# Moving the squaring and the low half of an FFN activation from ScalarE and VectorE to GpSimd in a fused mLSTM and RWKV block

**Profile.** One profiled execution on the slowest core, in us unless ns is written; L12 is line 12 of the kernel. 1 busy time (PEld: TensorE's weight loads), 2 busy tenths in 40 slices (PEclk: granted clock), 3 DMA queues, 4 the chain that ended last, 5 costly groups with the idle time before them and its releaser, 6 DMA issues.

```text
span 1718.9 us, 39419 instructions
## 1 busy us (share of the span) xinstructions
PE 1681.4 (98%) x13560; PEld 1488.0 (87%) x13560; DVE 1361.4 (79%) x3155; ACT 738.4 (43%) x1793; POOL 1012.2 (59%) x1510
## 2 busy tenths in 40 slices
PE   7899999999999999999999999999999999999996
PEld 4788889898889898889998888988888988888885
DVE  4687878888878887877888787888887888787774
ACT  3444344544434544434444434444444454434441
POOL 7166555666555666555566555656655566655555
PEclk9999999999999999999999999999999999999997
DMA  7000000000000000000000000000000000000000
GB/s 230 7 10 13 9 6 12 12 9 12 9 6 12 12 9 12 9 6 12 12 9 12 9 11 7 12 12 9 12 9 6 12 12 9 12 9 6 13 7 7
DMA packets 26378, 26.73 MB, mean 16 GB/s; under 512 B 4320, under 2 KB 22624, under 8 KB 26352
## 3 DMA queue, kind: packets, MB, share of 16 engines
q1 hardware_dynamic: 23888, 26.39, 4.8%
q10 hardware_dynamic: 2464, 0.01, 0.1%
HBM read 18.00 MB, written 8.39 MB: 15 GB/s over the span
## 4 chain that ended last, share of the span: by engine, by line
PE 89%; DVE 6%; issue 1%; POOL 0%; ACT 0%; POOLq 0%; DVEq 0%; ACTq 0%
PE ring L726 15%; PE ring L727 13%; PE ring L728 13%; PE ring L804 10%; PE ring L805 9%; PE ring L806 8%; PE num_ps L868 7%; PE num_ps L861 3%; DVE sr L1435 3%; PE sc_ps L828 2%; PE sc_ps L878 2%; PE sc_ps L815 2%; PE ring L889 2%; DVE q_dec L1452 1%; PE ring L775 1%
## 5 line engine op out<-in xcount | busy, mean ns | idle before, releaser
L1111 ACT ACTIVATE dec<-sc_ps,cols_aw 128x128 f32<-128x128 f32 x512 | 139.1, 382 | 397.4 <-PE sc_ps L815 396.0
L1184 POOL TENSOR_SCALAR_AFFINE_SELECT dec<-dec 128x1024 f32<-128x1024 f32 x64 | 70.2, 1097 | 179.1 <-ACT dec L1111 169.3
L1176 POOL TENSOR_TENSOR base<-base,xa 128x512 f32<-128x512 f32 x32 | 40.9, 1279 | 216.8 <-DVE xa L1411 216.8
L1190 POOL TENSOR_TENSOR sr<-sr,mhg_all 128x512 f32<-128x512 f32 x64 | 81.8, 1278 | 120.4 <-DVE sk L1445 120.4
L726 PE MATMUL ring<-xc_hi,wk_hi 128*128 128x256 f32 x512 | 148.0, 289 | 0.5 <-ACT q_t L1085 0.5
L727 PE MATMUL ring<-xc_lo,wk_hi 128*128 128x256 f32 x512 | 144.8, 283 | 0.0
L728 PE MATMUL ring<-xc_hi,wq_lo 128*128 128x256 f32 x512 | 144.8, 283 | 0.0
L726 PE MATMUL ring<-xc_hi,wq_hi 128*128 128x256 f32 x512 | 144.7, 283 | 0.0
L728 PE MATMUL ring<-xc_hi,wk_lo 128*128 128x256 f32 x512 | 144.7, 283 | 0.0
L727 PE MATMUL ring<-xc_lo,wq_hi 128*128 128x256 f32 x512 | 144.7, 283 | 0.0
L1441 DVE TENSOR_TENSOR sk<-ring,bs_all 128x512 f32<-128x512 f32 x64 | 44.3, 692 | 114.6 <-PE ring L806 114.6
(11 more groups left out here) (263 smaller groups left out, 5840.9 us busy)
## 6 DMA issues: line engine op xcount, KB each, us to landing
xin<-in_L_attn_x_dram SPq DMA_DIRECT2D x32, 256.0 KB, 2.8
out_dram<-base SPq DMA_DIRECT2D x64, 128.0 KB, 1.7
stage<-in_L_attn_W_q_dram SPq DMA_DIRECT2D x1, 1024.0 KB, 7.4
stage<-in_L_attn_W_k_dram SPq DMA_DIRECT2D x1, 1024.0 KB, 10.2
stage<-in_L_attn_W_v_dram SPq DMA_DIRECT2D x1, 1024.0 KB, 6.0
stage<-in_L_attn_W_o_dram SPq DMA_DIRECT2D x1, 1024.0 KB, 8.2
stage<-in_L_attn_W_skip_dram SPq DMA_DIRECT2D x1, 1024.0 KB, 10.4
ul<-in_L_attn_W_up_l_dram SPq DMA_DIRECT2D x1, 512.0 KB, 4.9
```

The source lines that it names most:

```text
L1111: ins = nc.scalar.activation(dec[:, j, i, :], sc_ps[:, j, i * T:(i + 1) * T], ACT.Exp, scale=-1.0, bias=cols_aw[:, c, hd:hd + 1])
L1184: nc.gpsimd.affine_select(out=d, in_=d, compare_op=ALU.is_ge, fill=0.0, base=0, pattern=[[0, H], [1, T]], channel_multiplier=-1).then_inc( ...
L1190: nc.gpsimd.tensor_tensor(sr[c][:], sr[c][:], mhg_all[:], ALU.mult).then_inc(gain_ready, 1)
```

**Timings so far.**

| | us |
|---|---|
| median of 3 runs | 1723.68 |
| lowest to highest | 1720.66 to 1723.97 |
| the profiled execution | 1720.66 |
| its span in the trace | 1718.9 |

**Task.**

```python
xr = mu_r * x + (1.0 - mu_r) * x_prev
xk = mu_k * x + (1.0 - mu_k) * x_prev
r = sigmoid(xr @ W_r.T)
k_act = square(relu(xk @ W_k.T))
ffn = r * (k_act @ W_v.T)
# the whole:
xn = layernorm(x)
out = x + mlstm_block(xn) + ffn(xn)
```

**Patch.** The square of the FFN activation `kact` leaves ScalarE and becomes a product on GpSimd. The low half of `kact` leaves VectorE and becomes a subtraction on GpSimd. The high half stays on ScalarE, but stands behind the eviction of q0 in its order and waits for GpSimd's square. Both GpSimd instructions stand behind the head norm of chunk 1 in GpSimd's order. The Relu that reads the bank stays where it is.

```diff
@@ ScalarE
-            def front_kact_high(kind, b, r, n):
-
-                bank, before = ring_use(kind, b, ("ffn_k", r, 0))
-                act.wait_ge(ring_emptied[bank], before + 1)
-                nc.scalar.activation(flat(kact[:]), flat(kact[:]), ACT.Square).then_inc(kact_ready, 1)
+            def front_kact_high(n):
+
                 act.wait_ge(kact_ready, n + 1)
                 nc.scalar.activation(flat(kact_halves[0][:]), flat(kact[:]), ACT.Copy).then_inc(kact_hi_ready, 1)
...
             def front_rest(kind, b, r, n):
-                front_kact_high(kind, b, r, n)
                 front_gates_low(kind, b, r, n)
                 front_gates(kind, b, r)
                 front_heads(kind, b, r, "q", 0)
+                front_kact_high(n)
                 front_exps(kind, b, r, n)
                 front_heads(kind, b, r, "q", 1)
                 front_heads(kind, b, r, "k", 0)
@@ GpSimd
+            def front_kact(kind, b, r, n):
+
+                bank, before = ring_use(kind, b, ("ffn_k", r, 0))
+                pool.wait_ge(ring_emptied[bank], before + 1)
+                nc.gpsimd.tensor_tensor(kact[:], kact[:], kact[:], ALU.mult).then_inc(kact_ready, 1)
+
+            def front_kact_low(n):
+
+                pool.wait_ge(kact_hi_ready, n + 1)
+                hi, lo = (a[:] for a in kact_halves)
+                nc.gpsimd.tensor_tensor(lo, kact[:], hi.bitcast(F32), ALU.subtract).then_inc(kact_lo_ready, 1)
+
...
             def front_first():
 
                 front_base("first", 0, 0)
+                front_kact("first", 0, 0, 0)
+                front_kact_low(0)
                 front_add("first", 0, 0, 0)
...
                     gain(b, h, 1)
                     norm(b, h, 1, *norm_scale(b, h, 1))
                     if front:
+                        front_kact(kind, b, h + 1, n + 1)
+                        front_kact_low(n + 1)
                         front_add(kind, b, h + 1, (h + 1) % 2)
@@ VectorE
-            def kact_low(n):
-
-                dve.wait_ge(kact_hi_ready, n + 1)
-                hi, lo = (flat(a[:]) for a in kact_halves)
-                nc.vector.tensor_tensor(lo, flat(kact[:]), hi.bitcast(F32), ALU.subtract).then_inc(kact_lo_ready, 1)
-
             def gate_rows(kind, b, r, n, h, link):
...
                 ins.then_inc(emptied, 1)
-                kact_low(n)
                 dve.wait_ge(gates_ready, n + 1)
```

**After the run.** New time over old: 1.0243, so slower.

The kernel after the change takes 1764.87 us (median of 4 runs, 1764.36 to 1765.54), against 1723.83 us before on the same chip: 41.0 us more, a ratio of 1.0243 with a 95% interval of 1.0225 to 1.0261. That lies within the predicted range of 1758 to 1790 us, in its lower part; the point forecast was 1774 us.

What follows compares the result with a forecast made beforehand. TensorE, busy 98% of the span, was taken as the bound; ffn_v's wait for GpSimd's chain in 31 fronts, 31 x 1.65 = about 51 us, gave 1774 us, range 1758 to 1790 us.

Steps and rivals of the forecast that it cites:

- neither the square on ScalarE nor the low half on VectorE held TensorE: At ffn_v: kact's halves were ready at 322.43 and 326.11 us, ffn_v started at 332.00 us, so moving them gives nothing.
- the chain starts only when the head norm ends, and that ffn_v waits for it: GpSimd behind chunk 1's norm, ended 330.14 us: low half ready about 333.7 us, wanted 332.00 us; about 1.7 us wait.
- the four handoffs: Between norm, square, high half, low half and ffn_v: about 0.1 us each, an estimate, on top of 3.19 us of work.
- the 1.86 us of room: The time between the end of chunk 1's head norm at 330.14 us and ffn_v's wanted start at 332.00 us.
- its variant of 1.04 us for each GpSimd instruction: Square and low half on GpSimd at 1.04 us each: still a wait of about 1.1 us, and 1757 us.
- taking the low half off VectorE gives nothing: VectorE is freed of 0.73 us, but its next instruction at 326.25 us waited for ScalarE's Tanh anyway: no gain.
- the other engines' work beside the chain is harmless: Not stated as a term: the prediction counted no slowing of VectorE or ScalarE by GpSimd's added instructions.
- strongest way to the other side: GpSimd instructions and handoffs take little more than half the count, the chain fits 1.86 us: 1723 us; chance of same 0.04.

**Why the prediction was right in direction and within its range, and what it missed.**

The main cause: the change puts two GpSimd instructions that read SBUF behind the head norm, and these make TensorE stand still in each of the 31 halves that have a front, by two ways that end at nearly the same time. By the first, ffn_v waits for the low half of kact, the end of a chain norm, square, high half, low half. By the second, the same two instructions hold up two of VectorE's gate chain, so that the exps, the eviction of q1 and the bank that k1 needs come late. Either way alone brings about the whole loss. With the second way removed (q1 evicted ahead of the exps) the kernel still took 1765.77 us, against 1764.87 us for the change. With the first way removed (the same work on spare data that nobody reads, the real low half early on VectorE) it took 1780.46 us. With the dependence alone and no work added on GpSimd it took 1744.19 us. With both ways absent (GpSimd instructions that only write, at the same place) it took 1723.6 us, as before.

**That neither the square on ScalarE nor the low half on VectorE held TensorE: right.** Before the change TensorE waited for neither half of kact.

**That the chain starts only when the head norm ends, and that ffn_v waits for it: right.** TensorE waited 43.2 us for GpSimd's low half, in 31 halves. From the end of the norm (337.40 us) to the start of ffn_v (341.09 us) it is 3.69 us; the prediction had 3.59 us, 3.19 us of work and 0.4 us of handoffs. Its parts were off in opposite directions: GpSimd's two instructions take 1.42 and 1.44 us, not 1.28, and the four handoffs, an estimate that came from no row, about 0.2 us in all, not 0.4. Its arithmetic was not quite its own terms: 3.59 less the 1.86 us of room is 1.73 us a half, which gives 54 us and 1777 us, while it summed 31 x 1.65 to 51 us and 1774 us. In the same way its variant of 1.04 us for each GpSimd instruction gives 1.25 us a half and 1762 us, not 1.1 us and 1757 us.

**That taking the low half off VectorE gives nothing: wrong, and this is the main term that made the sum too large.** The prediction looked only at VectorE's own next instruction, which waited for ScalarE. But the low half, 325.38 to 326.11 us, overlapped the second step of GpSimd's norm. In the timeline before:

```profile
325.65 1.37 POOL L1227 TENSOR_TENSOR hid<-hid,mh_sc 128x512 f32<-128x512 f32 x1
```

Without the low half on VectorE that step takes 1.05 us, and GpSimd's norm ends 0.3 us sooner: 2.17 us ahead of the time at which ffn_v is wanted (339.57 less 337.40), where it was 1.86 us. 3.69 less 2.17 gives the 1.52 us that ffn_v is late in that half. From the 1.73 us of the prediction's own terms, that is 0.31 us less for this term and 0.10 us more for the longer chain. Over the whole run the spans of the two traces differ by 44.6 us, or 1.44 us a half, and the medians by 41.0 us, or 1.32 us. The gap between these two is that the profiled execution of the kernel before (1720.66 us) was 3.2 us faster than its median, and that of the kernel after 0.4 us slower. The rest, from 1.52 to 1.44 us, I have not traced.

**That the other engines' work beside the chain is harmless: never examined, and wrong.** This is the second way. It costs nothing on top of the first only because both end together, and by that luck the forecast time held without it. In the half read after the change, q1's bank was free at 342.85 us, just before k1 was ready to start at 342.97 us. Without ffn_v's wait k1 would have been wanted at 339.57 + 1.91 = 341.48 us (in the trace before, k1 starts 1.91 us behind ffn_v), so TensorE would have stood still for 1.4 us there instead. The kernel before had no room on this way. In its timeline q1's eviction ended at 333.86 us and k1 started at 333.91 us:

```profile
333.05 0.81 ACT L1085 ACTIVATE q_t<-ring,q_bias 128x256 f32<-128x256 f32 x2
333.91 0.38 PE L726 MATMUL ring<-xc_hi,wk_hi 128*128 128x256 f32 x1
```

So the prediction's strongest way to the other side, that a chain short enough to fit leaves the time at 1723 us, was wrong too. With the low half alone on GpSimd the chain did fit in nearly all halves (ffn_v waited in one front of 31, for 1.1 us), and the kernel still took 1740.43 us, with a wait for the eviction of q1 in all 31.

**How it shows in a profile.** The waits of TensorE after the change name only GpSimd's low half. A second cause that ends just inside the first leaves no row there. What gave it away was a group that the change does not touch. The groups of instructions of VectorE, first before, then after:

```profile
L1381 DVE TENSOR_TENSOR rows_aw<-row_i,row_F 8x256 f32<-8x256 f32 x32 | 14.2, 442 | 1.1
...
L1393 DVE TENSOR_TENSOR row_i<-row_m,row_M 8x256 f32<-8x256 f32 x32 | 13.0, 406 | 0.0
```

```profile
L1399 DVE TENSOR_TENSOR row_i<-row_m,row_M 8x256 f32<-8x256 f32 x32 | 44.9, 1404 | 0.0
L1387 DVE TENSOR_TENSOR rows_aw<-row_i,row_F 8x256 f32<-8x256 f32 x32 | 35.1, 1096 | 1.1
```

**The hold itself.** Two instructions with two inputs in SBUF went from 0.44 and 0.41 us to 1.10 and 1.40 us on average, and in the half read each ended 0.27 us behind a GpSimd instruction that reads SBUF. Fills of 0.95 us at the same place left the two VectorE instructions beside them at 0.41 us. The Trainium skill, "SBUF — State Buffer", section "Who interferes with whom", says that a VectorE instruction with two SBUF inputs contends with a GpSimd instruction that reads SBUF and not with one that only writes it. The traces here agree: the two instructions were held, and the fills held nothing. The Trainium skill, "SBUF — State Buffer", section "SBUF: two separate sides", says that whichever of two such instructions starts first has the ports that the two engines share for its whole length, and the other is blocked. The traces agree here too: both held instructions started after GpSimd's and ended 0.27 us behind it, while L1397, which started 0.10 us before GpSimd's low half, took its 0.41 us.

**What to carry to other kernels.**

Moving work to an engine with time to spare moves it into that engine's order: ask what stands ahead of it there and when its result is wanted, for a busy share says nothing about either. Then ask what the moved instruction runs beside: in this kernel, VectorE instructions with two inputs in SBUF and GpSimd instructions that read SBUF held each other up, in both directions, and a chain on VectorE with no slack is hurt even if nothing depends on the moved work. When a trace names one wait, take that cause away in an experiment before calling it the cause: a second may stand right behind it.

**What was not expected of the hardware.**

The durations that the loop shows for the first part of the gate chain, its two scans above all, were never those of an undisturbed VectorE. In the front ahead of the loop GpSimd has no head norm to do. There, in the timeline of VectorE and GpSimd after the change, with the same two scans in the loop as the last two rows:

```profile
73.21 0.28 DVE L1379 TENSOR_SCALAR row_i<-row_i 8x256 f32<-8x256 f32 x1 [0.79 <-ACT row_f L1065]
...
73.73 0.68 DVE L1383 TENSOR_TENSOR_SCAN row_F<-chunk_keep,row_f 8x256 f32<-8x256 bf16 x1
74.45 0.74 DVE L1385 TENSOR_TENSOR_SCAN row_m<-row_f,row_m,row_i 8x256 f32<-8x256 f32 x1
...
69.01 1.04 POOL L1173 TENSOR_TENSOR kact<-kact 128x512 f32<-128x512 f32 x1 [9.45 <-ACT kact L1044]
...
334.73 1.58 DVE L1383 TENSOR_TENSOR_SCAN row_F<-chunk_keep,row_f 8x256 f32<-8x256 bf16 x1
336.34 1.59 DVE L1385 TENSOR_TENSOR_SCAN row_m<-row_f,row_m,row_i 8x256 f32<-8x256 f32 x1
```

In the loop, before the change as after it, the two scans take about 1.59 us each, beside the last steps of the norm. The first row's instruction takes 0.28 us here, 0.92 us in the half read before and 0.60 us after. In those two halves it ends 0.15 and 0.13 us behind the second step of the norm, so it moves with that step. The hold goes the other way as well. GpSimd's product takes 1.04 us in this front and 1.42 us in the loop, where the second scan still runs when it starts, and the last step of the norm takes 1.55 us beside the scans, against 1.27 us in chunk 0. An instruction's duration in a trace thus contains what it waited for inside, and that part moves when its neighbours on the other engine move: this is how the taking away of a 0.73 us difference on VectorE made GpSimd's norm end 0.3 us sooner.
